# Making the mask bytes of every third adjacency tile on GpSimd instead of VectorE, in stage one of a graph attention kernel

## What was changed

GpSimd makes the bytes of tiles 1, 4, 7, ... 34 (12 of the 48) with the same operation, ahead of its other work, and counts them in a semaphore of its own. VectorE makes the other 36. Whoever waited for a count of byte tiles waits for both counts.

```diff
+            POOL_EVERY, POOL_TO = 3, 36
...
+            def pool_makes(m):
+                return m % POOL_EVERY == 1 and m < POOL_TO
+            def by_pool(tiles):
+                return sum(1 for m in range(tiles) if pool_makes(m))
+            def wait_near(engine, tiles):
+                engine.wait_ge(near_ready, tiles - by_pool(tiles))
+                engine.wait_ge(near_pool, by_pool(tiles))
...
                     if m >= ASLOTS:
-                        sp.wait_ge(near_ready, m - ASLOTS + 1)
+                        if pool_makes(m - ASLOTS):
+                            sp.wait_ge(near_pool, by_pool(m - ASLOTS + 1))
+                        else:
+                            sp.wait_ge(near_ready, m - ASLOTS + 1 - by_pool(m - ASLOTS + 1))
                     sp.dma_start(adj_in(m), adj_t[m * P:(m + 1) * P, :]).then_inc(adj_loaded[m % ASLOTS], 16)
...
+                for m in range(POOL_TO):
+                    if pool_makes(m):
+                        pool.wait_ge(adj_loaded[m % ASLOTS], 16 * (m // ASLOTS + 1))
+                        nc.gpsimd.tensor_scalar(near[:, m, :], adj_in(m), 0.0, float(BOTH), ALU.is_gt, ALU.mult).then_inc(near_pool, 1)
                 pool.wait_ge(s2_max_ready, 1)
...
                     for n in range(bytes_made(m - 1), bytes_made(m)):
-                        to_bytes(n)
+                        if not pool_makes(n):
+                            to_bytes(n)
```

More of the change, by code:

```diff
@@ L202, in build @@
             adj_loaded = [sem(f"adj_loaded{i}") for i in range(ASLOTS)]
-            near_ready = sem("near_ready")
+            near_ready, near_pool = sem("near_ready"), sem("near_pool")
             ident_zero, ident_ready, consts = sem("ident_zero"), sem("ident_ready"), sem("consts")
@@ L338, in load_row @@
                     if h == 1:
-                        sp.wait_ge(near_ready, MT)
+                        wait_near(sp, MT)
                     if h >= 2:
@@ L717, in pos_mask @@
                     if s < GROUPS:
-                        dve.wait_ge(near_ready, (s + 1) * G)
+                        wait_near(dve, (s + 1) * G)
                     if s >= RING:
@@ L747, in join @@
                     if b < FIRST:
-                        dve.wait_ge(near_ready, MT)
+                        wait_near(dve, MT)
                     elif units_of(b)[0] < BIGS + FIRST:
@@ L951, in _ @@
                         neg_mask(s - 1)
+                assert bytes_made(MT - 1) >= POOL_TO
                 for m in range(bytes_made(MT - 1), MT):
```

## What the kernel has to compute

```python
h = jnp.einsum('ni,hif->hnf', x, W)              # x 6144 x 512, 8 heads of 64
s1 = jnp.einsum('hnf,hf->hn', h, a1)
s2 = jnp.einsum('hnf,hf->hn', h, a2)
scores = jax.nn.leaky_relu(s1[:, :, None] + s2[:, None, :], negative_slope=0.2)
scores = jnp.where(adj[None] > 0, scores, -9e15) # adj 6144 x 6144, int32
att = jax.nn.softmax(scores, axis=-1)
out = jnp.einsum('hnm,hmf->hnf', att, h)
out = jnp.transpose(out, (1, 0, 2)).reshape(6144, 512)
x = layernorm(x + jax.nn.elu(out))
```

## The kernel as it stood

| what | before |
|---|---|
| median of 3 runs | 426.62 us (425.86 to 427.0) |
| the profiled execution, its own time | 426.67 us |
| its span on the slowest core (all cores) | 424.9 us (421.2 to 424.9) |
| busy: PE, DVE, ACT, POOL | 405.9, 400.2, 360.7, 42.7 us |
| chain that ended last, by engine | PE 82%, DVE 5%, issue 1% |
| its largest lines | L1132 (stage two) 59%, L1072 (stage one) 21% |
| byte tiles on DVE (L662), 48 of them | about 0.56 us each |
| DMA share, 51.1 to 80 us and 80 to 110 us | 1.00 and 1.00 |

### Profiler output for the unedited kernel

How to read it: one execution, slowest core, us unless ns; L and a number is a source line. 1 busy time by engine, 2 the same in 40 slices (tenths; PEclk the granted TensorE clock), 3 DMA queues, 4 the chain that set the end, 5 groups by cost and what they waited for, 6 DMA issues and landing times.

```text
span 424.9 us, 13446 instructions; the slowest of 8 cores (421.2 to 424.9 us)
## 1 busy us (share of the span) xinstructions
PE 405.9 (96%) x5594; PEld 330.8 (78%) x5594; DVE 400.2 (94%) x616; ACT 360.7 (85%) x588; POOL 42.7 (10%) x50
## 2 busy tenths in 40 slices
PE   7899999999999999999999999999999999999970
PEld 2345444444444499999999999999999999999960
DVE  2689999899998899999999999999999999999995
ACT  4565655687878589999999999999999999999953
POOL 1000000000000000030040031022022013006001
PEclk9999999999999999999999999999999999999996
DMA  7947999999997271301461301211221121200004
GB/s 199 288 145 206 275 308 326 287 337 329 320 317 285 79 180 31 89 7 22 90 140 38 86 5 29 67 24 27 36 56 28 38 55 27 54 2 4 2 2 153
DMA packets 48017, 53.04 MB, mean 125 GB/s; under 512 B 33184, under 2 KB 33232, under 8 KB 47952
## 3 DMA queue, kind: packets, MB, share of 16 engines
q1 hardware_dynamic: 47952, 52.14, 42.6%
HBM read 44.14 MB, written 7.99 MB: 123 GB/s over the span
## 4 chain that ended last, share of the span: by engine, by line
PE 82%; DVE 5%; issue 1%; POOL 0%; DVEq 0%
PE psum L1132 59%; PE psum L1072 21%; PE psum L1057 1%; DVE vn L823 1%; DVE vn L832 1%; PE psum L1059 1%; DVE ring L657 0%; DVE vn L692 0%; DVE big L686 0%; DVE stats L840 0%; DVE work L809 0%; DVE near L662 0%; DVE pos L725 0%; DVE work L805 0%; DVE near L894 0%
## 5 line engine op out<-in xcount | busy, mean ns | idle before, releaser
L1132 PE MATMUL psum<-ring,pos 128*128 128x130 f16 x2304 | 162.9, 219 | 0.1
L1132 PE MATMUL psum<-vn,neg 128*128 128x130 f16 x2304 | 161.8, 220 | 0.0
L1132 PEld LDWEIGHTS psum<-ring,pos 128*128 128x128 fp8e4 x2304 | 139.4, 97 | 0.7 <-issue 0.7
L1132 PEld LDWEIGHTS psum<-vn,neg 128*128 128x128 fp8e4 x2304 | 138.2, 98 | 0.0
L527 ACT ACTIVATE sign<-s_b,s2p 128x768 int8<-128x768 f32 x156 | 135.1, 918 | 0.0
L1072 PE MATMUL psum<-w_hl,ring 128*128 128x512 f16 x564 | 128.9, 379 | 3.1 <-DVE ring L657 1.6
L527 ACT ACTIVATE w_hl<-s_b,s2p 128x768 int8<-128x768 f32 x140 | 118.1, 919 | 0.0
L1072 PEld LDWEIGHTS psum<-w_hl,ring 128*128 128x128 f16 x564 | 51.6, 97 | 61.1 <-ACT ring L474 3.6
L474 ACT ACTIVATE ring<-vn 128x512 f16<-128x512 f32 x48 | 29.8, 623 | 21.7 <-PE psum L1072 10.6
L725 DVE SCALAR_TENSOR_TENSOR pos<-sign,near 128x768 uint32<-128x768 uint32 x50 | 47.7, 954 | 0.0
L738 DVE TENSOR_SCALAR neg<-pos 128x1536 uint32<-128x1536 uint32 x46 | 44.8, 974 | 0.2
(11 more groups left out here) (106 smaller groups left out, 255.0 us busy)
## 6 DMA issues: line engine op xcount, KB each, us to landing
vn<-in_x_c SPq DMA_DIRECT2D x24, 512.0 KB, 7.7
work<-in_adj_t SPq DMA_DIRECT2D x20, 384.0 KB, 7.7
adj_more<-in_adj_t SPq DMA_DIRECT2D x18, 384.0 KB, 7.9
weighed_rows<-big SPq DMA_DIRECT2D x24, 260.0 KB, 7.4
big<-weighed_rows SPq DMA_DIRECT2D x16, 260.0 KB, 5.4
s_b<-in_adj_t SPq DMA_DIRECT2D x10, 384.0 KB, 7.8
s_b<-s_rows SPq DMA_DIRECT2D x8, 384.0 KB, 4.3
big<-weighed_rows SPq DMA_DIRECT2D x16, 130.0 KB, 2.7
```

Of the source, the lines that this page charges most:

```text
L1132: last = nc.tensor.matmul(acc_of(h, j, side), mask[:, s % RING, t, j * P:(j + 1) * P].bitcast(f8), values, start=first and j == rows[0], s ...
```

## A guess before measuring

The prediction took TensorE to set the pace in stage one almost everywhere, bounding the gain by its 1.0 us of waits. 426.6 - 0.8 to 1.0 gives about 425.8 us, range 424.6 to 428.0 us.

## Timing with the edit

Change in run time: +0.26%.

The ratio to the kernel before is 1.0026, 95% interval 1.0015 to 1.0038: slower by 1.1 us (0.6 to 1.6) of 426.6 us. The forecast was 425.8 us; 427.7 us (426.6 x 1.0026) lies inside the range of 424.6 to 428.0 us, but on the other side. The median of all 21 runs, 428.44 us, lies above the range, but holds three runs in which one die had a lower clock and took longer; the ratios leave those out, so the text goes by ratios.

What follows compares the result with a forecast made beforehand.

Steps and rivals of the forecast that it cites:

- TensorE sets the pace, and one wait of 0.8 us at 51 us is to be had: Stage one, 20 to 165 us: TensorE waited only 1.0 us, 0.8 us of it for VectorE's low half, which the change covers.
- Elsewhere the GpSimd tiles can only free VectorE time that nobody waits for: Stage one, away from the 51 us wait: the other nine tiles free 4.2 us of VectorE that lies on no path.
- The adjacency slots come free no later, since GpSimd does not queue behind the other VectorE work.: Stage one's adjacency slots: moving byte tiles to GpSimd delays no slot; a tile there takes about 2 us, one in some 6 us.
- VectorE's instructions beside GpSimd are not longer: VectorE beside GpSimd: no stretching, since the sign tile took 0.61 us next to GpSimd's 0.85 and 0.46 us.
- the strongest way to the other side: Stage one: sharing with GpSimd holds VectorE up by over 0.47 us per tile; 429 us at 2 us each; slower 0.23.
- a full 2 us for each tile: Stage one, contention case: each GpSimd tile holds VectorE up 2 us, making it some 4.6 us late at 51 us; 429 us.
- The size of the relief, bounded at 1.0 us by TensorE's waits: Stage one: the gain is 0.8 to 1.0 us, at most the 1.0 us TensorE lost; stage two keeps it.

## Review

### Why the prediction was wrong

The main cause of the measured outcome (slower by 0.26%, 1.1 us) is that a byte tile on GpSimd keeps its adjacency slot for 3.1 us. SyncE issues all transfers in order, so what stands behind the reload of that slot, loads of x and of other adjacency tiles, goes out late, while the transfers have little room to catch up. With the same GpSimd instructions reading from a fixed area, so that the slots were free on landing, the ratio fell from 1.0026 to 0.9990, 1.5 us, and the intervals do not meet. With small instructions that kept the slots for 3.3 us on average, at times for over 5, it was 1.0051; with the same kind for 2.3 us 0.9969; with none 0.9966.

- **TensorE sets the pace, and one wait of 0.8 us at 51 us is to be had.** Right. TensorE's idle time from 20 to 51 us fell from 0.95 to 0.26 us on average of the cores.
- **Elsewhere the GpSimd tiles can only free VectorE time that nobody waits for.** Right for the gain, and incomplete: this step looked at what is removed and not at what is held. From 51 to 148 us TensorE's idle time rose from 0.17 to 1.08 us on average, and to 2.36 us on one core. The average rise of 0.9 us is more than the 0.7 us gained before 51 us. How much it adds that the time is that of the slowest core was not isolated.
- **"The adjacency slots come free no later, since GpSimd does not queue behind the other VectorE work."** This is the step that failed. The prediction had an estimate for GpSimd's tile (2 us) beside it and did not follow it into SyncE's queue. The tile took 3.1 us, up to 4.3, where VectorE needs 0.56. SyncE's waits for slots from 80 to 110 us grew from 12.5 to 14.1 us on the mean of the cores; with the slots free on landing they were 10.3 us. With VectorE making all 48 tiles and 12 slots given free 2.0 us later by a small GpSimd instruction, they were 16.8 us, and the kernel was 4.9 us slower (ratio 1.0116). The table of the kernel before had the warning: DMA share 1.00 from 51 to 110 us. The share from 80 to 110 us fell from 1.00 to 0.96 in the change, and was 1.00 again with the slots free on landing.
- **VectorE's instructions beside GpSimd are not longer.** Wrong; the prediction named it as the strongest way to the other side and gave "slower" a chance of 0.23. The rows behind it showed GpSimd working on six elements per partition. Where it worked on 384 in that stretch (1.00 us from 218.00 us), VectorE's instruction beside it read from psum. Timeline of the kernel before:

```profile
217.82 0.98 DVE L784 TENSOR_TENSOR work<-psum,ratio_hl 128x780 f32<-128x780 f32 x1
```

  With 768 elements beside it, VectorE's low half took 1.31 instead of 0.68 us. With VectorE making all 48 tiles and GpSimd working beside it for nothing, the kernel was 2.8 us slower (ratio 1.0065, 1.0047 to 1.0084). The price given to it, a full 2 us for each tile, was too high: VectorE's busy time grew by 3.5 us for 12 instructions, 0.3 us each. In the change it takes 3.1 us (398.3 less 395.2 us with GpSimd idle) of the 4.8 us that the 12 tiles free (400.0 less 395.2).
- **The size of the relief, bounded at 1.0 us by TensorE's waits.** It fits. With VectorE relieved of the 12 tiles, GpSimd doing nothing and nothing held, the ratio was 0.9966, 1.5 us faster (0.8 to 2.1); the forecast of 0.8 to 1.0 us lies in that interval. TensorE's idle time from 20 to 148 us fell by 0.95 us.

Summed in order, from ratios times 426.6 us: relief and free slots -1.5 us, GpSimd's work beside VectorE +1.0 us (not settled by the times alone), the held slots +1.5 us, in all +1.1 us (rounded terms). The last term has intervals that do not meet behind it. The terms are not independent of their order: with small instructions in place of the byte work a hold of 2.3 us cost 0.1 us, which is not clear of zero, and one of 3.3 us, with its longest at 5.8 us, cost 3.6 us.

On the shared resource, the Trainium skill, "SBUF — State Buffer", section "Who interferes with whom", says that a VectorE instruction with two inputs in SBUF contends with a GpSimd instruction that reads SBUF, that one with at most one such input and outside the two-port modes does not, and that in a two-port mode whoever issues first gets the shared ports for the whole instruction while the other fully blocks. The trace agrees on who is hit: the low half, with two inputs in SBUF, was stretched to 1.31 us, while the product that reads psum and one input in SBUF kept its 0.68 us in all 35 cases right behind a GpSimd start. It does not show a block for the whole of the other instruction: VectorE lost 0.63 us behind a GpSimd instruction of 2.81 us, and its next two-input instruction ran in 0.68 us while that one was still under way.

What stays open: why moving only tiles 1, 4 and 7 (ratio 0.9997, 0.9984 to 1.0010) did not show its 0.7 us in the time. TensorE idled 0.2 us more than before from 51 to 148 us, after waits for x on two cores, with no GpSimd byte tile at work; the rest may be noise, and no run isolates it. Open too is how the price of a hold grows: 12 holds of 3.1 us cost 1.5 us with GpSimd's byte work beside VectorE, and 12 uneven holds of 3.3 us cost 3.6 us without it. A better version, for example with SyncE's loads of x ahead of the reloads, was not tried.

### What to carry to other kernels

When work moves to a slower engine, ask first how long it keeps its input buffer, and then what stands behind the reload of that buffer in the queue that issues it. An idle engine is free only if its latency is: here 3.1 us instead of 0.56 us in one slot of five delayed transfers that had nothing to do with it. Where the transfers run at a share of 1.00, as they did here, a late issue is hard to make up for, and a wait list in which TensorE waits for nobody doesn't show how near the limit is.

Before counting on GpSimd beside a full VectorE, look for rows of the same size and the same operands on both; rows of six elements say nothing.

### What was not expected of the hardware

- Of VectorE's instructions that started inside a GpSimd byte tile of the change, 49 on the 8 cores were stretched by over 0.1 us, by 0.5 us on average. 38 of them ended 1.2 to 2.4 us after GpSimd's start, whose own duration was 2.8 us or more; the other 11 had started 2.3 to 3.3 us behind it, near its end.
- A small GpSimd instruction has no fixed duration here. The power of 128x6 elements, with the same inputs each time, took 1.34 to 2.74 us in stage one, and the maximum of 128x6 elements 0.22 to 1.88 us. What sets it was not isolated.
- The cost of holding a slot rises steeply: 0.1 us of time, not clear of zero, for 12 holds of 2.3 us, and 3.6 us for 12 of 3.3 us on average.
